# The gate's copy ahead of its tanh, and VectorE's first product as a step with its own semaphore

## What was changed

ScalarE writes the copy first and the tanh second. GpSimd's product waits for the first of the two (`2 * c + 1`) in place of both. VectorE's two products of a unit are two steps of the list, `silu/n` and `up/n`; in the list each `silu/n` stands directly ahead of its `up/n`, and all other steps keep their order and their banks. The first product raises a semaphore of its own, `s_silu_done`, on which the second waits, and on which ScalarE waits before it writes the buffers `gt` and `gb` again; before it waited for the second product, `s_h_done`.

```diff
-    ... gate/1@0 up/0@6 fetch/0/1 gate/2@2 ...
+    ... gate/1@0 silu/0 up/0@6 fetch/0/1 gate/2@2 ...
...
+        s_silu_done = sem("silu_done")
...
                     act.wait_ge(s_gate_ps, c + 1)
                     if c >= 2:
-                        act.wait_ge(s_h_done, c - 1)
-                    A(gt[0:rows, c % 2, :], one_bank(step)[0:rows, :], ACT.Tanh, bias=bgh[0:rows, j:j + 1], scale=0.5).then_inc(s_gate_act, 1)
-
+                        act.wait_ge(s_silu_done, c - 1)
                     half, bias = (0.5, bgh) if j == PAIRS else (1.0, bg)
                     A(gb[0:rows, c % 2, :], one_bank(step)[0:rows, :], ACT.Identity, bias=bias[0:rows, j:j + 1], scale=half).then_inc(s_gate_act, 1)
+                    A(gt[0:rows, c % 2, :], one_bank(step)[0:rows, :], ACT.Tanh, bias=bgh[0:rows, j:j + 1], scale=0.5).then_inc(s_gate_act, 1)
...
-                    pool.wait_ge(s_gate_act, 2 * c + 2)
+                    pool.wait_ge(s_gate_act, 2 * c + 1)
                     pool.wait_ge(s_wb_in[k % 2], 32 * (k // 2 + 1))
                     pw(gb[:, c % 2, :], gb[:, c % 2, :], wb[:, k % 2, j % 2, :], ALU.mult).then_inc(s_ga_done, 1)
...
-            def expert(n):
+            def silu(n):
...
-                link(V.scalar_tensor_tensor(out=h, in0=gt[0:rows, n % 2, :], scalar=1.0,
-                                            in1=gb[0:rows, n % 2, :], op0=ALU.add, op1=ALU.mult))
+                V.scalar_tensor_tensor(out=h, in0=gt[0:rows, n % 2, :], scalar=1.0,
+                                       in1=gb[0:rows, n % 2, :], op0=ALU.add, op1=ALU.mult).then_inc(s_silu_done, 1)
+
+            def product(n):
+
+                j = n % STEPS
+                rows = INNER if j == PAIRS else P
+                h = hs[0:INNER, n // STEPS % 2, :] if j == PAIRS else h1[:, n % HR, :]
+                dve.wait_ge(s_silu_done, n + 1)
                 if j == PAIRS:
                     up = one_bank(("gate", n))[INNER:2 * INNER, :]
...
+                elif kind == "silu":
+                    silu(c)
                 elif kind == "up":
-                    expert(c)
+                    product(c)
```

More of the change, by code:

```diff
@@ L106 @@
     wb/0 max/0/0/0/2@0 max/0/0/1/0@3 scale1/1 max/0/0/1/1@5 max/0/0/1/2@1 wb/1 turn1/1@0 max/0/0/2/0@5 max/0/0/2/1@1
[L107 to L140, removed]
@@ L141 @@
-    norm1/3 values1/2@1 down/35 score/2/0/1/1@0 score/2/0/1/2@2 max/2/1/2/2@4 gate/37@6 up/36@0 max/2/1/3/0@1
-    max/2/1/3/1@3 values/2/0/0@5 scale1/3 turn1/3@6 back/2/0/0 up/37@2 gate/38@3 queries1/3@0 up/38@6 keys1/3@3
-    gate/39@0 router1/3@2 max/2/1/3/2@4 gate/40@6 wb/19 down/36 score/2/0/2/0@2 store/3 score/2/0/2/1@4
-    values/2/0/1@1 minus/2/1@0 wb/20 down/37 back/2/0/1 up/39@2 score/2/0/2/2@5 score/2/0/3/0@0 score/2/0/3/1@3
-    down/38 up/40@5 gate/41@6 choose1/3 back/2/0/2 score/2/0/3/2@0 gate/42@3 down/39 values/2/0/2@4 score/2/1/0/0@2
@@ L146 @@
[L146 to L160, removed]
@@ L161 @@
-    values/3/0/3@6 gate/61@5 down/57 score/3/1/1/1@0 score/3/1/1/2@2 up/60@6 down/58 norm/3/0 gate/62@0 wb/30
+    max/0/0/2/2@3 gate/1@0 silu/0 up/0@6 fetch/0/1 gate/2@2 max/0/0/3/0@0 max/0/0/3/1@3 queries1/1@5 max/0/0/3/2@3
+    router1/1@0 picks0/2@1 down/0 probs0/2@3 minus/0/0@6 silu/1 up/1@5 max/0/1/0/0@3 max/0/1/0/1@0 gate/3@6
+    max/0/1/0/2@2 down/1 max/0/1/1/0@4 score/0/0/0/0@0 score/0/0/0/1@2 silu/2 up/2@6 max/0/1/1/1@4 max/0/1/1/2@0
+    score/0/0/0/2@2 down/2 score/0/0/1/0@2 score/0/0/1/1@4 silu/3 up/3@6 max/0/1/2/0@2 score/0/0/1/2@0 max/0/1/2/1@4
@@ new lines @@
+    gate/4@6 keys1/1@1 gate/5@5 silu/4 up/4@4 gate/6@3 max/0/1/2/2@0 values/0/0/0@6 back/0/0/0 down/3
+    score/0/0/2/0@4 wb/2 max/0/1/3/0@2 wb/3 score/0/0/2/1@0 silu/5 up/5@6 silu/6 up/6@5 score/0/0/2/2@2
+    score/0/0/3/0@0 values/0/0/1@4 values/0/0/2@6 score/0/0/3/1@2 back/0/0/1 store/1 wb/4 fetch/1/0 max/0/1/3/1@0
+    max/0/1/3/2@4 down/4 score/0/0/3/2@1 gate/7@0 down/5 down/6 minus/0/1@4 back/0/0/2 gate/8@0 silu/7 up/7@4 wb/5
+    max/1/0/0/0@5 max/1/0/0/1@2 max/1/0/0/2@0 down/7 gate/9@6 values/0/0/3@4 score/0/1/0/0@0 back/0/0/3
@@ new lines @@
+    score/0/1/0/1@2 silu/8 up/8@6 score/0/1/0/2@0 gate/10@5 max/1/0/1/0@2 silu/9 up/9@6 down/8 score/0/1/1/0@4
+    score/0/1/1/1@2 max/1/0/1/1@0 values/0/1/0@6 max/1/0/1/2@2 score/0/1/1/2@0 gate/11@4 silu/10 up/10@5 down/9
+    back/0/1/0 gate/12@3 wb/6 silu/11 up/11@2 score/0/1/2/0@0 score/0/1/2/1@5 values/0/1/1@4 score/0/1/2/2@0
+    score/0/1/3/0@2 back/0/1/1 silu/12 up/12@6 fetch/1/1 gate/13@5 down/10 max/1/0/2/0@2 choose1/1 score/0/1/3/1@0
+    norm/0/0 values/0/1/2@4 score/0/1/3/2@2 max/1/0/2/1@0 max/1/0/2/2@5 back/0/1/2 down/11 hidden0/2@2 silu/13
@@ new lines @@
+    up/13@6 down/12 wb/7 max/1/0/3/0@0 max/1/0/3/1@4 max/1/0/3/2@2 values/0/1/3@6 max/1/1/0/0@0 gate/14@4 turn/0/0
+    max/1/1/0/1@2 back/0/1/3 gate/15@5 hidden1/2@0 minus/1/0@2 silu/14 up/14@3 weights1/1@6 silu/15 up/15@0 norm/0/1
+    values1/1@3 down/13 wb/8 max/1/1/0/2@2 score/1/0/0/0@5 max/1/1/1/0@0 gate/16@4 max/1/1/1/1@2 score/1/0/0/1@5
+    wb/9 down/14 silu/16 up/16 down/15 score/1/0/0/2@2 max/1/1/1/2@5 score/1/0/1/0@0 gate/17@4 turn/0/1 down/16
+    max/1/1/2/0@5 score/1/0/1/1@0 max/1/1/2/1@2 end/0 out1/0@4 gate/18@5 silu/17 up/17@6 score/1/0/1/2@0
@@ new lines @@
+    max/1/1/2/2@2 values/1/0/0@4 wb/10 max/1/1/3/0@0 wb/11 max/1/1/3/1@2 fin/0@6 gate/19@5 out0/2@0 back/1/0/0
+    silu/18 up/18@5 max/1/1/3/2@2 back0/2 down/17 gate/20@4 norm1/2 silu/19 up/19@5 score/1/0/2/0@0 down/18 load/3
+    score/1/0/2/1@3 score/1/0/2/2@1 values/1/0/1@6 scale1/2 gate/21@0 silu/20 up/20@4 wb/12 down/19 score/1/0/3/0@4
+    turn1/2@3 gate/22@0 score/1/0/3/1@4 minus/1/1@1 back/1/0/1 silu/21 up/21@3 gate/23@2 router1/2@0 norm0/3
+    queries1/2@4 silu/22 up/22@3 back/1/0/2 score/1/0/3/2@1 values/1/0/2@0 down/20 silu/23 up/23@4 scale0/3
@@ new lines @@
+    score/1/1/0/0@5 score/1/1/0/1@0 choose1/2 values/1/0/3@2 score/1/1/0/2@5 score/1/1/1/0@3 turn0/3@1 gate/24@0
+    keys1/2@5 down/21 store/2 down/22 back/1/0/3 weights1/2@1 keys0/3@5 gate/25@4 router0/3 inner0/3@1 down/23
+    back/1/1/0 score/1/1/1/1@3 score/1/1/1/2@0 values/1/1/0@6 score/1/1/2/0@2 score/1/1/2/1@4 scores0/3@0 gate/26@3
+    fetch/2/0 wb/13 silu/24 up/24@5 silu/25 up/25@4 back/1/1/1 values/1/1/1@6 score/1/1/2/2@1 score/1/1/3/0@4
+    gate/27@0 down/24 max/2/0/0/0@1 max/2/0/0/1@3 score/1/1/3/1@5 fetch/2/1 silu/26 up/26@0 down/25 gate/28@1
@@ new lines @@
+    max/2/0/0/2@4 values/1/1/2@2 score/1/1/3/2@3 back/1/1/2 max/2/0/1/0@5 silu/27 up/27@0 down/26 picks0/3@3
+    max/2/0/1/1@5 gate/29@1 silu/28 up/28@4 max/2/0/1/2@5 max/2/0/2/0@2 wb/14 max/2/0/2/1@0 gate/30@4 norm/1/0
+    down/27 probs0/3@5 down/28 wb/15 max/2/0/2/2@0 max/2/0/3/0@2 values/1/1/3@4 max/2/0/3/1@5 max/2/0/3/2@0
+    gate/31@3 gate/32@2 silu/29 up/29@6 silu/30 up/30@5 hidden0/3@0 minus/2/0@2 back/1/1/3 down/29 max/2/1/0/0@0
+    max/2/1/0/1@4 max/2/1/0/2@2 turn/1/0 norm/1/1 silu/31 up/31@6 hidden1/3@0 score/2/0/0/0@4 silu/32 up/32@2
@@ new lines @@
+    gate/33@0 down/30 silu/33 up/33 score/2/0/0/1@3 score/2/0/0/2@5 turn/1/1 score/2/0/1/0@1 down/31 wb/16 down/32
+    max/2/1/1/0@5 max/2/1/1/1@3 max/2/1/1/2@1 down/33 gate/34@0 out1/1@6 wb/17 max/2/1/2/0@0 wb/18 max/2/1/2/1@4
+    gate/35@3 silu/34 up/34@2 gate/36@1 end/1 out0/3@4 fin/1@3 silu/35 up/35@0 back0/3 down/34 norm1/3 values1/2@1
+    down/35 score/2/0/1/1@0 score/2/0/1/2@2 max/2/1/2/2@4 gate/37@6 silu/36 up/36@0 max/2/1/3/0@1 max/2/1/3/1@3
+    values/2/0/0@5 scale1/3 turn1/3@6 back/2/0/0 silu/37 up/37@2 gate/38@3 queries1/3@0 silu/38 up/38@6 keys1/3@3
@@ new lines @@
+    gate/39@0 router1/3@2 max/2/1/3/2@4 gate/40@6 wb/19 down/36 score/2/0/2/0@2 store/3 score/2/0/2/1@4
+    values/2/0/1@1 minus/2/1@0 wb/20 down/37 back/2/0/1 silu/39 up/39@2 score/2/0/2/2@5 score/2/0/3/0@0
+    score/2/0/3/1@3 down/38 silu/40 up/40@5 gate/41@6 choose1/3 back/2/0/2 score/2/0/3/2@0 gate/42@3 down/39
+    values/2/0/2@4 score/2/1/0/0@2 score/2/1/0/1@0 silu/41 up/41@5 silu/42 up/42@6 score/2/1/0/2@0 score/2/1/1/0@2
+    fetch/3/0 back/2/0/3 wb/21 values/2/0/3@4 gate/43@5 down/40 max/3/0/0/0@0 score/2/1/1/1@2 max/3/0/0/1@5 down/41
@@ new lines @@
+    max/3/0/0/2@0 max/3/0/1/0@2 wb/22 score/2/1/1/2@5 values/2/1/0@4 wb/23 score/2/1/2/0@5 score/2/1/2/1@0
+    back/2/1/0 gate/44@3 silu/43 up/43@2 max/3/0/1/1@0 score/2/1/2/2@5 down/42 max/3/0/1/2@3 norm/2/0 down/43
+    max/3/0/2/0@5 max/3/0/2/1@0 values/2/1/1@4 back/2/1/1 gate/45@6 weights1/3@2 silu/44 up/44@5 values/2/1/2@3
+    back/2/1/2 score/2/1/3/0@1 gate/46@0 silu/45 up/45@4 score/2/1/3/1@5 max/3/0/2/2@2 down/44 max/3/0/3/0@4
+    turn/2/0 score/2/1/3/2@0 max/3/0/3/1@2 down/45 silu/46 up/46@5 gate/47@4 back/2/1/3 values/2/1/3@0 gate/48@4
@@ new lines @@
+    silu/47 up/47@5 down/46 max/3/0/3/2@0 max/3/1/0/0@3 fetch/3/1 gate/49@2 silu/48 up/48@5 down/47 norm/2/1
+    gate/50@4 wb/24 silu/49 up/49@3 values1/3@0 gate/51@5 minus/3/0@6 silu/50 up/50 max/3/1/0/1@0 max/3/1/0/2@2
```

(16 more changed lines are left out.)

## The program it belongs to

```python
def silu(x):
    return x * jax.nn.sigmoid(x)
x = hidden_states.reshape(T, h)
aff = jax.nn.sigmoid(jnp.dot(x, Wr) + br)
top_v, top_i = jax.lax.top_k(aff, K)                    # K = 8 of E = 32
top_w = top_v / (jnp.sum(top_v, axis=-1, keepdims=True) + 1e-09)
w_full = zeros((T, E)).at[arange(T)[:, None], top_i].set(top_w)
shared = jnp.dot(silu(jnp.dot(x, Wg_s) + bg_s) * (jnp.dot(x, Wu_s) + bu_s), Wd_s) + bd_s
gate = silu(jnp.einsum('th,ehi->eti', x, Wg) + bg[:, None, :])
up = jnp.einsum('th,ehi->eti', x, Wu) + bu[:, None, :]
down = jnp.einsum('eti,eih->eth', gate * up, Wd) + bd[:, None, :]
routed = jnp.einsum('te,eth->th', w_full, down)
```

## Baseline

| | |
|---|---|
| median of three runs | 466.66 us |
| profiled execution, its own time | 467.08 us |
| its span | 465.3 us |
| granted TensorE clock, mean | 0.993 |
| TensorE busy | 443.4 us, 95% |
| VectorE busy | 380.2 us, 82% |
| ScalarE busy | 279.3 us, 60% |
| GpSimd busy | 263.3 us, 57% |
| chain that ended last, shares by engine | TensorE 73%, VectorE 17%, ScalarE 3%, issue 3%, DMA 2%, GpSimd 1% |

### One profiled run, no edit

The page is one execution under the profiler, slowest core; times in us unless marked ns, Lnnn a source line. Parts: engine busy times, 40 slices in busy tenths (PEclk is TensorE's granted clock), DMA queues, the critical chain, the costliest instruction groups (busy, mean ns, idle before and its releaser), DMA issues.

```text
span 465.3 us, 8546 instructions
## 1 busy us (share of the span) xinstructions
PE 443.4 (95%) x3046; PEld 216.0 (46%) x3046; DVE 380.2 (82%) x814; ACT 279.3 (60%) x456; POOL 263.3 (57%) x236
## 2 busy tenths in 40 slices
PE   7999986999999999999999999999999999999994
PEld 4565454544444445544444534555344454444331
DVE  1544589898998998988988987889899999977785
ACT  3655675457657536558967445457855556577650
POOL 5140631437556667538755285727757667558982
PEclk9999999899999999999999999999999999999998
DMA  7910199938863504104598804025891663122101
GB/s 263 378 33 1 31 293 196 144 89 279 150 126 70 114 1 100 42 6 132 177 220 139 158 2 94 1 68 173 231 158 34 127 106 96 46 69 72 47 1 45
DMA packets 54953, 52.54 MB, mean 113 GB/s; under 512 B 5087, under 2 KB 44543, under 8 KB 54271
## 3 DMA queue, kind: packets, MB, share of 16 engines
q1 hardware_dynamic: 54910, 52.00, 46.6%
HBM read 37.47 MB, written 13.89 MB: 110 GB/s over the span
## 4 chain that ended last, share of the span: by engine, by line
PE 73%; DVE 17%; ACT 3%; issue 3%; DMA 2%; POOLq 1%; POOL 1%; SPq 1%; DVEq 0%; ACTq 0%
PE banks L800 11%; PE banks L807 10%; PE banks L819 9%; PE banks L838 8%; PE banks L890 5%; DVE nmax L1353 4%; PE banks L739 3%; PE banks L754 3%; PE banks L730 3%; PE banks L733 3%; PE banks L832 3%; PE banks L895 2%; PE banks L778 2%; DMA oc<-in_x 2%; PE banks L901 2%
## 5 line engine op out<-in xcount | busy, mean ns | idle before, releaser
L1153 POOL TENSOR_TENSOR gb<-gb,wb 128x512 f32<-128x512 f32 x64 | 83.2, 1302 | 87.9 <-ACT gb L1042 70.2
L1057 ACT ACTIVATE pk<-banks 128x1024 f32<-128x1024 f32 x96 | 94.8, 1023 | 32.5 <-PE banks L838 30.4
L1146 POOL TENSOR_SCALAR_AFFINE_SELECT pk<-pk 128x512 f32<-128x512 f32 (+1 forms) x96 | 79.7, 841 | 30.6 <-ACT pk L1057 30.3
L1039 ACT ACTIVATE gt<-banks,bgh 128x512 f32<-128x512 f32 (+1 forms) x68 | 46.7, 687 | 78.0 <-PE banks L800 58.0
L1353 DVE TENSOR_REDUCE nmax<-banks 128x8 f32<-128x1024 f32 x64 | 76.0, 1215 | 3.8 <-PE banks L838 3.3
L800 PE MATMUL banks<-xnt,wg 128*128 128x512 f32 x128 | 69.4, 626 | 0.8 <-DVE nmax L1353 0.7
L819 PE MATMUL banks<-h,wd 128*128 128x512 f32 x128 | 66.7, 613 | 1.1 <-DVE h L1336 1.1
L807 PE MATMUL banks<-xnt,wu 128*128 128x512 f32 x128 | 66.6, 611 | 0.0
L1336 DVE SCALAR_TENSOR_TENSOR h<-banks,bu,h 128x512 f32<-128x512 f32 x64 | 48.1, 751 | 11.5 <-PE banks L807 9.6
L1157 POOL TENSOR_TENSOR orms<-oms,minus_half 128x32 f32<-128x32 f32 x8 | 45.0, 5629 | 12.9 <-DVE oms L1386 12.8
L1329 DVE SCALAR_TENSOR_TENSOR h<-gt,gb 128x512 f32<-128x512 f32 x64 | 47.7, 745 | 2.6 <-POOL gb L1153 2.6
(11 more groups left out here) (261 smaller groups left out, 672.7 us busy)
## 6 DMA issues: line engine op xcount, KB each, us to landing
wb<-wt_scratch SPq DMA_DIRECT2D x64, 256.0 KB, 4.3
parts_scratch<-parts SPq DMA_DIRECT2D x16, 384.0 KB, 3.2
qa<-parts_scratch SPq DMA_DIRECT2D x32, 192.0 KB, 5.2
ka<-parts_scratch SPq DMA_DIRECT2D x32, 192.0 KB, 6.6
parts_scratch<-parts SPq DMA_DIRECT2D x16, 256.0 KB, 3.5
parts_scratch<-parts SPq DMA_DIRECT2D x16, 128.0 KB, 2.8
ha<-in_wkq SPq DMA_DIRECT2D x1, 1024.0 KB, 5.0
wb<-in_wvo SPq DMA_DIRECT2D x1, 1024.0 KB, 7.6
```

Of the source, the lines that this page charges most:

```text
L1039: A(gt[0:rows, c % 2, :], one_bank(step)[0:rows, :], ACT.Tanh, bias=bgh[0:rows, j:j + 1], scale=0.5).then_inc(s_gate_act, 1)
L1057: A(dst.rearrange("p (h m) q -> p m h q", m=2), two_banks(step).rearrange("p m (h q) -> p m h q", q=cols), ACT.Exp, scale=SCALE1).then_inc ...
L1146: pool.affine_select(out=dst, in_=dst, compare_op=ALU.is_ge, fill=0.0, base=0, pattern=[[0, heads], [1, P]], channel_multiplier=-1).then_i ...
L1153: pw(gb[:, c % 2, :], gb[:, c % 2, :], wb[:, k % 2, j % 2, :], ALU.mult).then_inc(s_ga_done, 1)
```

## Expected

TensorE was taken to set the pace, busy 443.4 of 465.3 us. About 1.2 us from product waits and a few tenths from bank waits gave 466.66 - 1.5 = 465.2 us, between 462.8 and 467.0.

## Measured

The edit cost 1.1% of the run time.

The changed kernel took 471.32 us, the median of four runs (470.55 to 473.14), against 466.22 us for the kernel before with a fourth run added. The ratio is 1.011, with a 95% interval of 1.0071 to 1.0148: about 5 us slower, and outside the range forecast. The granted TensorE clock does not account for it: at 0.997 the changed kernel took 470.89 us, and the kernel before took 465.97 to 467.32 us in six runs at 0.996.

A forecast was written before the change was run, and what follows sets the result against it.

The forecast's parts named there:

- GpSimd's product and ScalarE's next pair are both released earlier: GpSimd's product starts about 0.6 to 0.7 us sooner; ScalarE's nine waits for the gate buffers shrink by about 0.8 us each.
- VectorE hardly depends on GpSimd: At VectorE's wait for GpSimd's gate product: only 2.6 us idle in two places, so the sooner product gains little.
- The gain of 1.5 us: Whole kernel: about 1.2 us from two product waits and a few tenths from TensorE's bank waits, 466.66 to 465.2 us.
- The two waits for GpSimd's product: VectorE's idle time for GpSimd's product, 2.6 us in two places, of which about 1.2 us would be gained.
- The way to a slower kernel that the prediction priced: GpSimd's product beside more VectorE work: 0.4 us on each of 64 products, 17% of chain, adds 4.4 us; slower: 0.09.
- the list is the same and nothing is added: On every engine the steps keep their order and no arithmetic is added; VectorE's self-wait between products costs nothing new.

## Review

### Why the prediction was wrong

The main cause: GpSimd's gate product, which now needs only the first of ScalarE's two operations, begins just ahead of a VectorE operation that reads two operands from SBUF, and VectorE's operation then takes 1.50 to 1.76 us in place of 0.68. Eight of these add 7.8 us to VectorE's busy time; the span of the profiled execution grew by 4.7 us (470.0 against 465.3). With GpSimd's wait for both operations put back, and everything else as changed, the kernel took 467.47 us in place of 471.32. With GpSimd's product cut from 1.27 to 0.25 us, by doing 32 of its 512 columns, the changed kernel took 464.45 us and the kernel before 465.09, so that nothing of the loss is left.

- **That GpSimd's product and ScalarE's next pair are both released earlier was right.** GpSimd's wait for ScalarE fell from 70.2 to 52.2 us, ScalarE's for VectorE from 17.9 to 8.1.
- **The step that failed was that VectorE hardly depends on GpSimd, because it sat idle for it only 2.6 us.** In its place eight operations of VectorE grew longer, by 7.8 us together. The 2.6 us hold only the waits on semaphores, which end before an instruction starts. VectorE can also wait for GpSimd inside an instruction, and that shows as a longer duration with no idle time at all. The trace before had the sign of it: the first product's longest was 1334 ns at a median of 681. It had the reason as well: at one place VectorE began 0.52 us ahead of GpSimd's next product, which is less than the 0.6 us by which the change moves GpSimd forward.
- **The gain of 1.5 us did not appear.** The two waits for GpSimd's product were worth 1.2 us by the forecast. VectorE's wait for it did fall from 2.6 to 1.1 us, but up to 138 us the changed kernel was ahead by 0.35 us only. With only the earlier release of the gate buffers, and ScalarE's order and GpSimd's wait as before, the kernel took 467.44 us against 466.42: no gain that can be measured, and one first product of 1.61 us came with it.
- **The way to a slower kernel that the prediction priced, 471 us, with a chance of 0.09 for slower at all, ended at the measured time by luck: its sum is another.** It spread 0.4 us over all 64 products and took the 17% that VectorE has of the chain for the share that reaches the end. Measured, most products did not change (median 681 and 682 ns), eight operations lost about 1 us each, and for 7.8 us lost on VectorE the span grew by 4.7, a far larger share than 17%. At 138 us, for one, the chain of the changed kernel runs through a first product of 1.50 us and then the second, for which TensorE's next matmuls wait 0.54 us; there the chain before held TensorE alone. Its chance was far too low: that GpSimd's product runs beside VectorE's work was named, but the distance between the starts on the two engines was not read.
- **That the list is the same and nothing is added was no protection.** Every engine kept its order, and still an earlier start on GpSimd made instructions on VectorE longer.

The Trainium skill, "SBUF — State Buffer", section "Who interferes with whom", says that a VectorE instruction with two SBUF inputs contends with a GpSimd instruction that reads SBUF, and that issue order decides which of them blocks. The traces agree on both: 1.76 us for VectorE where GpSimd began 0.06 us ahead, 0.68 us where VectorE began 0.52 us ahead, and GpSimd's product took 1.71 us in place of 1.27 where VectorE began 0.19 us ahead. The second product, which reads one operand from PSUM, kept its 751 ns.

### What to carry to other kernels

Before a GpSimd operation is released sooner, look in the timeline for the VectorE operations with two SBUF operands that begin just ahead of it, and compare that lead with the shift: here VectorE had led by 0.19 to 0.52 us at seven of the eight places, against a shift of about 0.6 us, and each place that the shift turned round cost it 0.8 to 1.1 us. Read the longest duration of a group beside its median, not only its idle time; a wait inside an instruction stands in no table of waits. A wait added to keep the two apart can cost more than the meetings (485.96 against 471.32 us here), because GpSimd's later work stands behind it.

### What was not expected of the hardware

Whichever engine begins second loses, GpSimd too, and what it loses depends on how much of the first one's instruction is left. Behind a gate product VectorE's 128x512 operations with two SBUF operands lost up to 1.08 us and ended 0.54 to 0.55 us after it every time, though a first product takes 0.68 us when it meets nothing. A gate product that began behind VectorE took 1.29 us where 0.16 us of VectorE's operation was left, against a median of 1.27; where 0.58 us was left, it took 1.71:

```profile
427.08 0.77 DVE L1329 SCALAR_TENSOR_TENSOR h<-gt,gb 128x512 f32<-128x512 f32 x1
...
427.27 1.71 POOL L1153 TENSOR_TENSOR gb<-gb,wb 128x512 f32<-128x512 f32 x1
```

That is from the kernel before; after, at this unit, GpSimd is first, and VectorE takes 1.63 us. So VectorE first was the cheaper order here: its operation is the shorter one, and GpSimd has 2% of the chain after, VectorE 24%.

It is not only operations with two operands in SBUF that are held. The cast into `topf` (128x8, one operand) took 0.98 us after, begun 0.33 us behind the start of a gate product, and 0.17 us at the same step before. Such small ones stand in both traces; all that is not the eight adds 0.7 us net to VectorE's busy time (8.5 less 7.8).

Not every GpSimd operation holds VectorE up for its whole duration. In the timeline after, near the end, the power of `oms` runs on GpSimd for 5.83 us, and a VectorE operation with two SBUF operands begins and ends within it:

```profile
455.18 5.83 POOL L1163 TENSOR_TENSOR orms<-oms,minus_half 128x32 f32<-128x32 f32 x1 [0.88 <-DVE oms L1401]
...
456.43 0.68 DVE L1410 TENSOR_TENSOR on<-oc,orms 128x512 f32<-128x512 f32 x1
```

It took its usual 0.68 us. The same page of the Trainium skill, in its section "SBUF: two separate sides", has the one that starts first hold the ports that the two engines share for the whole instruction; the gate's product of 1.27 us agrees with that and this power of 5.83 us does not, and the measurement decides. What sets the two apart was not tried.
